# Moving weight folds from four and a half row blocks to six, two of them between V tiles, and spreading the copies of W1 over four blocks

**Profile.** One profiled execution on the slowest core, in us unless ns is written; L12 is line 12 of the kernel. 1 busy time (PEld: TensorE's weight loads), 2 busy tenths in 40 slices (PEclk: granted clock), 3 DMA queues, 4 the chain that ended last, 5 costly groups with the idle time before them and its releaser, 6 DMA issues.

```text
span 1392.3 us, 27798 instructions; the slowest of 8 cores (1370.0 to 1392.3 us)
## 1 busy us (share of the span) xinstructions
PE 1286.4 (92%) x9409; PEld 672.2 (48%) x9579; DVE 588.4 (42%) x1133; ACT 534.6 (38%) x997; POOL 93.0 (7%) x143
## 2 busy tenths in 40 slices
PE   3977999989989999999899999998999999989998
PEld 2434545545545444444354444455555555555444
DVE  5122263553644634645434327655553141125304
ACT  3330222332231222322221200476887788776110
POOL 3000100010110000100000000212011010000000
PEclk9998999999999999999999999999999999999999
DMA  9998763996995995997996715413461112225763
GB/s 217 194 193 139 130 186 102 171 180 165 172 254 115 192 203 128 194 224 148 245 246 157 188 50 150 94 37 118 114 191 62 62 62 66 89 47 174 249 213 121
DMA packets 154118, 210.30 MB, mean 151 GB/s; under 512 B 90112, under 2 KB 98560, under 8 KB 150144
## 3 DMA queue, kind: packets, MB, share of 16 engines
q1 hardware_dynamic: 138720, 167.59, 48.1%
q0 software_dynamic: 15264, 40.93, 18.0%
HBM read 174.44 MB, written 46.14 MB: 158 GB/s over the span
## 4 chain that ended last, share of the span: by engine, by line
PE 68%; DMA 14%; SPq 6%; DVE 5%; issue 4%; ACT 1%; another core or an unknown queue 1%; POOL 0%; DVEq 0%; ACTq 0%; POOLq 0%
PE ps_w L664 19%; PE ps_m L719 6%; PE ps_m L685 6%; PE ps_w L899 6%; PE ps_m L769 6%; DMA xa<-xt 5%; SPq L1523 4%; PE ps_m L957 4%; PE ps_m L857 4%; DMA w1s<-w 3%; PE ps_m L899 3%; DMA x2n_d<-xn 3%; PE ps_x L932 3%; PE ps_kv L932 2%; PE ps_kv L724 2%
## 5 line engine op out<-in xcount | busy, mean ns | idle before, releaser
L664 PE MATMUL ps_w<-xh,w1s 128*128 128x512 bf16 x1987 | 458.7, 381 | 10.0 <-DMA w1s<-w 6.0
L664 PEld LDWEIGHTS ps_w<-xh,w1s 128*128 128x128 bf16 x2048 | 195.1, 98 | 238.6 <-issue 21.0
L1330 ACT ACTIVATE hb<-ps_w,cf_sb 128x512 bf16<-128x512 f32 x135 | 92.2, 683 | 456.2 <-PE ps_w L664 307.2
L769 PE MATMUL ps_m<-uw,sT 128*128 128x512 bf16 x569 | 141.2, 379 | 8.9 <-DVE x1buf L1074 3.6
L899 PE MATMUL ps_w<-w1s,kt_sb 65*128 65x512 bf16 x384 | 142.8, 383 | 5.1 <-DVE w1s L1241 1.1
L719 PE MATMUL ps_m<-vw,xh 128*128 128x512 bf16 x492 | 138.6, 382 | 2.9 <-DVE sp L1043 2.9
L724 PE MATMUL ps_kv<-wkv_sb,xh 128*128 128x128 bf16 x512 | 112.6, 220 | 14.2 <-DMA vw<-varr 13.1
L1074 DVE SCALAR_TENSOR_TENSOR xa<-ps_m,sg,xa 128x512 f32<-128x512 f32 x96 | 71.5, 744 | 103.2 <-PE ps_m L769 89.9
L1387 ACT ACTIVATE vupt_sb<-ps_w 128x512 bf16<-128x512 f32 x179 | 104.4, 600 | 26.9 <-PE ps_kv L932 17.2
L1387 ACT ACTIVATE q2l_sb<-ps_w 128x512 bf16<-128x512 f32 x179 | 104.5, 599 | 24.7 <-PE ps_kv L932 13.3
L685 PE MATMUL ps_m<-xh,w1s 128*128 128x512 bf16 x373 | 92.9, 379 | 2.4 <-ACT vupt_sb L1387 0.9
(11 more groups left out here) (169 smaller groups left out, 1416.7 us busy)
## 6 DMA issues: line engine op xcount, KB each, us to landing
xa<-xt SPq DMA_DIRECT2D x128, 256.0 KB, 7.0
xsb<-xt SPq DMA_DIRECT2D x54, 512.0 KB, 9.3
w1s<-w_d SPq DMA_DIRECT2D x32, 512.0 KB, 3.7
x_d<-x1buf SPq DMA_DIRECT2D x12, 1024.0 KB, 6.8
w1s<-w POOLq DMA_DIRECT2D x16, 512.0 KB, 38.7
mix<-wq POOLq DMA_DIRECT2D x32, 256.0 KB, 9.4
mix<-wop POOLq DMA_DIRECT2D x32, 256.0 KB, 10.0
w_d<-w1s SPq DMA_DIRECT2D x16, 512.0 KB, 10.3
```

Of the source, the lines that this page charges most:

```text
L664: mm = t.matmul(pw[:, :], w1s[:, 2048 * b + 128 * k:2048 * b + 128 * k + 128], xh[a % 2][:, 512 * k:512 * k + 512], start=(k == 0), stop=( ...
L769: mm = t.matmul(pu[:, :], sl[:, 128 * c:128 * c + 128], uw[:, 2048 * c + 512 * nn: 2048 * c + 512 * nn + 512], start=(c == 0), stop=(c == 3))
L1330: s.activation(hb[b % 4][:, :], pw[:, :], AF.Relu, bias=b1[:, b:b + 1]).then_inc(S['relu'], 1)
```

**Timings so far.**

| | before |
|---|---|
| median of 3 runs | 1382.29 us (1379.41 to 1387.47) |
| the profiled execution, its own time | 1393.84 us |
| its span, slowest core (core 0) | 1392.3 us |
| spans of the 8 cores | 1370.0 to 1392.3 us |
| TensorE busy | 1286.4 us, 92% of the span |
| VectorE busy | 588.4 us, 42% |
| ScalarE busy | 534.6 us, 38% |
| GpSimd busy | 93.0 us, 7% |
| DMA moved | 210.30 MB, mean 151 GB/s |
| chain that ended last | PE 68%, DMA 14%, SPq 6%, DVE 5% |

**Computes.**

```python
x = x + 0.5 * ffn(layernorm(x), U, V, W1, b1, W2, b2)
x = x + attn(layernorm(x), Wq, Wk, Wv, q_to_latent, v_up, Wo)
x = x + 0.5 * ffn(layernorm(x), U, V, W1, b1, W2, b2)

def ffn(x):                       # 8 experts of rank 64, softly mixed
    h = relu(x @ W1 + b1)         # W1 is 2048 x 2048
    alpha = softmax(h @ W2 + b2)  # (tokens, 8)
    vx = einsum('krd,bsd->bskr', V, x)
    uvx = einsum('kdr,bskr->bskd', U, vx)
    return einsum('bsk,bskd->bsd', alpha, uvx)

def attn(x):                      # 16 heads, keys and values of 64 latent columns
    q_latent = einsum('bthd,hdl->bthl', x @ Wq.T, q_to_latent)
    # causal softmax over x @ Wk.T, plus half the logit again in a band of 64;
    # values x @ Wv.T, raised by v_up, then Wo
```

**Modification.** Before, the folds stand at m = 2 to 15 of blocks 2 to 5 (14 a block) and at m = 2 to 9 of block 6, none in block 7, and the 16 copies of W1 are issued one after each W1 part of block 6. After, blocks 2 to 6 have ten folds each: at m = 2, 4, 6, 8, 10, 12, 13 and 15, one after V tile 0 and one after V tile 2; block 7 has the last fourteen, at m = 0 to 13. The copies of W1 are issued at m = 2, 6, 10 and 14 of blocks 2 to 5. Waits for the last stores of folds go to the places that first need them.

```diff
+FOLD_AT = {(b, m): 10 * (b - 2) + i for b in range(2, 7)
+           for i, m in enumerate((2, 4, 6, 8, 10, 12, 13, 15, 16, 18))}
+FOLD_AT.update({(7, m): 50 + m for m in range(14)})
...
+def fold_entry(b, m):
+    f = FOLD_AT.get((b, m))
+    if f is None:
+        return []
+    return [('FQ', f // 2, f % 2, 0) if f < 32 else
+            ('FO', (f - 32) // 4, f % 4, 0)]
...
-            f = 14 * (b - 2) + m - 2
-            if b >= 2 and m >= 2 and f < 64:
-                o.append(('FQ', f // 2, f % 2, 0) if f < 32 else
-                         ('FO', (f - 32) // 4, f % 4, 0))
-        o += back_half(b)
+            o += fold_entry(b, m)
+        for e in back_half(b):
+            o.append(e)
+            if e[0] == 'V':
+                o += fold_entry(b, 16 + e[2])
...
                 elif st == 'QX':
+                    if a == 0:
+                        for i in range(2):
+                            v.wait_ge(R['fos'][i], 256)
...
-                elif st == 'W1' and a == 6:
-                    y.wait_ge(R['w1l'][b], 16)
-                    y.dma_start(out=w1_d[b],
-                                in_=w1s[:, 2048 * b:2048 * b + 2048]
+                elif st == 'W1' and 2 <= a < 6 and b % 4 == 2:
+                    m = 4 * (a - 2) + b // 4
+                    y.wait_ge(R['w1l'][m], 16)
+                    y.dma_start(out=w1_d[m],
+                                in_=w1s[:, 2048 * m:2048 * m + 2048]
                                 ).then_inc(S['w1sv'], 16)
                 elif st == 'W1' and a == 7:
                     if b == 0:
                         for i in range(4):
-                            y.wait_ge(R['fos'][i], 256)
+                            y.wait_ge(R['fos'][i], 128)
...
                     if a == 7:
+                        for i in range(4):
+                            y.wait_ge(R['fos'][i], 256)
```

**Effect.** Run time stayed within half a per cent, up by 0.40%.

| | before | after |
|---|---|---|
| median, first comparison (21 runs each) | 1382.29 us | 1389.31 us |
| ratio after / before, 95% interval | | 1.0040 (1.0022 to 1.0058) |
| profiled execution: time, span of its slowest core | 1393.84, 1392.3 us | 1387.24, 1385.7 us |
| spans of its 8 cores | 1370.0 to 1392.3 us | 1371.4 to 1385.7 us |

The changed kernel is 0.4% slower, 5.5 us (3.0 to 8.0), although its profiled execution has the shorter span. The medians of all runs contain disturbed executions; the ratios leave them out and are what is argued from.

A forecast was written before the change was run, and what follows sets the result against it. The prediction took TensorE to bound the stretch, with its own work unchanged. It summed 1382.3 us before, plus 8 us of new stalls, less 6.5 us gained, to about 1384 us, with a range of 1372 to 1394 us.

The forecast's parts named there:

- Loss of 1.6 us in each of five blocks, 8 us in all, from handover, cast and SP1: Back half of blocks 2 to 6: V3 waits for a handover (0.17 us), the cast (0.69) and SP1 (0.69).
- Folds moved into block 7 are free of waits: Block 7, its DMA engines busy for 0.57 of the time, was said to have room for its fourteen folds.
- Gain of 6 to 7 us from fewer late loads of weights and x rows: Blocks 2 to 6: this much of TensorE's 10.2 us of listed waits, and as much in smaller ones, would go.
- The 10.2 us of waits that were summed: Before the change: folds waited 3.2 and 3.1 us for weights, and one in block 6 3.9 us for a bank.
- V2 waits for SP0 too, which costs little: Back half of a block: SP0 ends just before V1 does, so V2's wait costs little; no size given.
- Spreading the copies keeps blocks 2 to 5 as full and frees block 6: Blocks 2 to 5 swap four folds (384 KB each) for four copies (512 KB each); block 6 loses its burst.
- The strongest other way: Even DMA traffic removes some 18 us of idle in blocks 2 to 6, giving 1372 us; over 0.5% faster had 0.26.

The follow-up runs named there:

- no fold in the back half: The changed kernel with the two folds between V tiles of blocks 2 to 6 put at m = 9 and 14 instead; ratio 0.9973 to the kernel before.

**Why the prediction held, and why its gain was too large.**

The main cause of the outcome is one entry's place in VectorE's list. Two of each block's folds stand between V tiles, and take banks from the ring of three; V3 then needs V1's bank, which VectorE frees (SP1) only after it has cast the fold behind V2. TensorE stands still for 1.6 us in each of blocks 2 to 6, on every core. With that fold put behind SP1, and nothing else changed, blocks 2 to 6 fell from 475.5 to 466.9 us on their quickest cores and the kernel went from 1.0040 to 0.9983 of the kernel before, 7.9 us (some 3 to 13 us by the two intervals).

- **Loss of 1.6 us in each of five blocks, 8 us in all, from handover, cast and SP1.** Right in mechanism and size: gaps of 1.61 us, 8.1 us a core, and 7.9 us of time when taken away. Two small slips in the sum cancel, which is luck: it had one handover where there are two (0.18 us before the cast, 0.15 us after SP1), and 0.69 us for the cast, where SP1 starts 0.60 us after the cast does.
- **Folds moved into block 7 are free of waits.** Right. Block 7 grew by 6.2 us, the folds' own work of 0.44 us each, without a gap.
- **Gain of 6 to 7 us from fewer late loads of weights and x rows.** This is the term that was mis-sized. The loss of 8 us and the measured 5.5 us (3.0 to 8.0) leave 2.5 us; without the stall the kernel is 2.4 us faster than before (its interval reaches from 6.9 us faster to 2.2 us slower), and with no fold in the back half 3.7 us (1.0 to 6.5). The quickest cores say the same: blocks 2 to 7 took 620.8 us before and 618.4 us with that one fold behind SP1. The 10.2 us of waits that were summed came from the slowest core of one execution. That core waited 20 us in blocks 2 to 6; core 7 of the same trace waited 2.2 us. And the execution was a long one: its cores' mean span was 1380.3 us and its slowest core's 1392.3 us, while over 17 later runs of the kernel before, on one chip, the means were 1373.7 and 1383.1 us.
- **V2 waits for SP0 too, which costs little.** V2 is the third V tile of a block, SP0 the scaling of the first. True on the cores where data were in time. In the changed kernel's trace V2 stood for 6.7, 3.7, 3.0 and 1.8 us on four cores, in blocks 2 and 3, because ScalarE sat in a wait for a store (6.9 to 8.8 us) ahead of the exponential that SP0 needs, and on three of the four TensorE then ran for a while at 1.2 GHz. The two with the longest waits were the slowest cores of that trace, and in blocks 2 to 6 the four together took 22 us more than the quickest cores, 2.8 us on the mean of all eight; the sum had no term for it. With 14 folds a block and two of them between V tiles the kernel took 1.52% more than before, 21 us, where the regular gaps account for 8; how the rest divides stays open.
- **Spreading the copies keeps blocks 2 to 5 as full and frees block 6.** Right for the pair: DMA share went from 0.95 to 0.90 in block 2 of core 0 and from 0.93 to 0.69 in block 6. But the two moves depend on each other: the spread copies with the old 14 folds a block made the kernel 0.76% slower (10.5 us), with the new folds they make no difference that was measured (1.0040 for 1.0052).
- **The strongest other way: an even spread takes most of the idle out, 18 us.** Not seen. In the trace of the kernel before, if every late load vanished, the mean of the cores would lose some 12 us in blocks 2 to 6 (485.4 us against the quickest core's 475.5 us less its own 2.2 us of waits), and most executions are shorter than that one, so have less to lose. The nearest to it, no fold in the back half, is 3.7 us faster than before.

The forecast of 1384 us, within half a per cent and leaning slower, stands against 1382.29 x 1.0040 = 1387.8 us; the 3.8 us between them are about what the gain was counted too high.

**What to carry to other kernels.**

When entries are put between users of a ring of banks, write down for each later user whose bank it now gets, and which entry of the releasing engine's list frees it: here moving one cast behind one multiply was worth some 0.6%. Read what a gain could be from the quietest core and from several executions, not from the slowest core of one; its waits are the unlucky ones. A move of traffic can cost 10 us alone and nothing beside another move, so price the pair and each alone.

**What the runs showed of the hardware.**

- The quickest cores repeat to 0.1 us: blocks 2, 3 and 4 of the changed kernel took 94.4 us on 5, 7 and 7 of the 8 cores, and with the stall removed 92.6 us on 3, 7 and 8. A change of 1.8 us a block can be read from one trace this way, while the time of the slowest core scatters by 3 to 4 us (standard deviation) from run to run of the kernels before and after.
- A late transfer can cost twice. Core 3 of the changed kernel lost 5.5 us in block 3 (99.9 for 94.4 us): the gap of 3.7 us, and the rest in the stretch at a clock of 0.51 behind it. It need not: in another kernel a gap of 3.65 us was followed by full clock. Summed over the 8 cores, blocks 2 to 6 ran at half clock for 31 us in the kernel before, 14 us in the changed kernel, 27 us with its one fold behind SP1, 3 us with no fold in the back half, and 102 us with the copies spread over blocks of 14 folds. These are sums over one execution of each kernel, and small differences between them say nothing.
